# Four heads of scores side by side in one layer, and new orders of work around attention in both

### Which function is being tuned?

```python
# layer 0 (layer 1: the same without the mask `bias`, with b_Q, b_K, b_V, b_O added)
q = einsum('bfd,dnh->bfnh', layernorm(x), wq) * 32 ** -0.5      # 16 heads of 32
k = einsum('btd,dnh->btnh', ctx, wk)                            # 154 keys
v = einsum('btd,dnh->btnh', ctx, wv)
weights = softmax(einsum('btnh,bfnh->bnft', k, q) + bias)
x = x + einsum('bfnh,nhd->bfd', einsum('bnft,btnh->bfnh', weights, v), wo)
```

### What was edited?

- Layer 1: `quad` replaces `pair`. It issues the same products for four heads before the next of the four steps, into banks 2, 3, 4, 5 at once, and the fifth unit (`rest`) goes to bank 1 or 4. `body_quads` gives a new order on TensorE and ScalarE; the scores and exponentials of quad 0 of the next group are computed at the end of a body, between the projections.
- Layer 0: `pair` stays. `turn_max` moves behind the third projection; ScalarE's `high_queries(n, 3)` moves ahead of the wait for the reciprocals.
- Keys and values, both layers: each value product of four is issued as two halves after successive key products, in banks 4 and 5; the statistics and the scale of token group 1 are made there; the last clearing of `vb` touches half the elements.
- Loads: wv ahead of the first tokens; tokens of group 1 ahead of the masks.

```diff
+            token_scale(pool, layer, 1)                     # GpSimd, in the setup
...
             def ahead(g, b):
                 bias(g)
-                rstd(g + 1)
+                bias(g + 1)
...
+            def half_value(k):
+                v = k // 2
+                b, tail = v // 2, v % 2 == 1
+                if k % 2 == 0:
+                    pe.wait_ge(sem("v_in" if tail else "wv_in"), (layer + 1) * 16 * (4 * C if tail else 1))
+                    pe.wait_ge(sem("v_free"), layer * 4 + v + 1)
+                for c in (0, 1) if k % 2 == 0 else (2, 3):
+                    keys = ctx_b[:, b, c, :] if tail else ctx_sb[:, b, c, 0:KA]
+                    mm = pe.matmul(bank[4 + v % 2][:], keys, wv[:, c, :], start=(c == 0), stop=(c == C - 1),
+                                   skip_group_check=True)
...
             for u in range(B * QUADS):
...
-                if q == 1:
...
-                if q == 3:
...
+                if u >= 1:
+                    half_value(u - 1)
+            half_value(2 * QUADS - 1)
...
@@ dve_kv
+                if u == 3:
+                    token_stats(dve, layer, 1)
-                if u % QUADS == 1:
+                if u in (2, 6):
...
-                if u % QUADS == 3:
+                if u in (4, 7):
+                    b = u // 7
...
-                ms = dve.memset(vb[KB * j:KB * j + DUP, :, :, :], 0.0)
+                halves = vb[KB * j:KB * j + DUP, :, :, :].rearrange("p b q (h r n) -> p (b q) h r n", h=2, r=2)
+                ms = dve.memset(halves[:, :, :, j % 2, :], 0.0)
...
+        def quad_bank(q, j, last):
+            return bank[(2, 3, 4, 5, 1 if q == 0 or last else 4)[j]]
...
+            def quad(g, b, q, n=None, last=False):
+                G = layer * GROUPS + g
+                if q == 0:
+                    pe.wait_ge(sem("a_mh"), at(ATT, "a_mh", G, 1))
+                    pe.wait_ge(sem("o_free"), at(ATT, "o_free", G, 3))
+                    drained(G, 0)
+                else:
+                    drained(G, 5 * q - 1 if q == 1 or last else 5 * q)
+                if n is not None and q >= 2:
+                    pe.wait_ge(sem("qm_free"), at(ATT, "qm_free", layer * GROUPS + n, 10 if q == 2 else 14))
+                heads = [(j, slice(DH * j, DH * j + DH), slice(KA * j, KA * j + KA)) for j in range(4)]
+                for j, rows, cols in heads:
+                    pe.matmul(quad_bank(q, j, last)[:], kh[rows, b, q, cols], qh[rows, q, :], start=True, stop=False)
+                for j, rows, cols in heads:
+                    pe.matmul(quad_bank(q, j, last)[:], kh[rows, b, q, cols], ql[rows, q, :], start=False, stop=False)
+                for j, rows, cols in heads:
+                    pe.matmul(quad_bank(q, j, last)[:], kl[rows, b, q, 0:KA], qh[rows, q, :], start=False, stop=False)
+                for j, rows, cols in heads:
+                    pe.matmul(quad_bank(q, j, last)[:], sel[rows, j, q:q + 1].broadcast_to([DH, KA]), neg_max[rows, :],
+                              start=False, stop=True).then_inc(sem("sc_done"), 1)
...
+            def body_quads(g, b, n, bn_, nn):            # the branch with a next group
+                    turn(n, (0, 1), G)
+                    quad(g, b, 1)
                     turn(n, (2, 3))
+                    values(g, b, 0)
+                    queries(n, 0, before=G)
+                    rest(g, b, 1)
+                    shifts(n, bn_, 0, G)
+                    queries(n, 1)
+                    quad(g, b, 2, n)
+                    values(g, b, 1)
+                    rest(g, b, 2)
+                    shifts(n, bn_, 1, G)
+                    quad(g, b, 3, n)
+                    values(g, b, 2)
+                    queries(n, 2, before=G)
+                    rest(g, b, 3)
+                    shifts(n, bn_, 2, G)
+                    values(g, b, 3)
                     queries(n, 3)
                     shifts(n, bn_, 3)
                 spread_sums(g)
                 project_high(g, 0)
                 project_high(g, 1)
                 project_low(g, 0)
                 project_low(g, 1)
+                if n is not None:
                     turn_max(n)
+                project_high(g, 2)
+                project_low(g, 2)
+                if n is not None:
+                    quad(n, bn_, 0)
+                    rest(n, bn_, 0)
+                project_high(g, 3)
+                project_low(g, 3)
...
@@ body, layer 0: the end of it
                 project_low(g, 1)
-                if more:
-                    turn_max(n)
-                for t in (2, 3):
-                    project_high(g, t)
-                    project_low(g, t)
+                project_high(g, 2)
+                project_low(g, 2)
+                if more:
+                    turn_max(n)
+                project_high(g, 3)
+                project_low(g, 3)
...
@@ act_att
+            def scale_values(g, n):
+                if layer == 0 and n is not None:
+                    high_queries(n, 3)
                 for half in range(2):
                     cols = slice(GW // 2 * half, GW // 2 * half + GW // 2)
                     act.wait_ge(sem("a_rc"), at(ATT, "a_rc", G, half + 1))
                     act.activation(rch[:, cols], rc[:, cols], ACT.Copy).then_inc(sem("a_rh"), 1)
-                    if half == 0 and more:
+                    if layer == 1 and half == 0 and n is not None:
                         high_queries(n, 3)
...
@@ dve_att, ahead
                     if q == 0:
-                        stats(g + 1)
                         normalise(g + 1)
...
@@ loads
+                sp.dma_start(wv[:], w[1].rearrange("(p c) n -> p c n", c=C)).then_inc(sem("wv_in"), 16)
                 if layer == 0:
                     sp.dma_start(xr[:, 0:GT, :], x_tiles[:, 0:GT, :]).then_inc(sem("x_in"), 16)
-                sp.dma_start(wv[:], w[1].rearrange("(p c) n -> p c n", c=C)).then_inc(sem("wv_in"), 16)
...
+            sp.wait_ge(sem("x_in"), 16)
+            sp.dma_start(xr[:, GT:2 * GT, :], x_tiles[:, GT:2 * GT, :]).then_inc(sem("x_in"), 16)
             sp.wait_ge(sem("kv_over"), 4)
...
             load_masks(0, 0)
-            load_x(1)
             load_x(2)
```

More of the change, by code:

```diff
@@ L417, in pe_kv @@
         def pe_kv(pe, layer):
+            def half_value(k):
[8 more added lines that the diff above has]
+                                   skip_group_check=True)
+                if k % 2 == 1:
+                    mm.then_inc(sem("v_done"), 1)
             pe.wait_ge(sem("k_in"), (layer + 1) * 32)
@@ L556, in pe_att, with drained, turn @@
         def pe_att(pe, layer):
-            def turn(g, tiles):
+            def drained(G, units):
+                if layer == 0:
+                    pe.wait_ge(sem("a_ev"), at(ATT, "a_ev", G, units + 2))
+                else:
+                    pe.wait_ge(sem("p_done"), at(ATT, "p_done", G, units))
+            def turn(g, tiles, before=None):
                 G = layer * GROUPS + g
@@ L564, in turn @@
                         pe.wait_ge(sem("o_free"), at(ATT, "o_free", G, 2))
+                    if t == 0 and before is not None:
+                        drained(before, 5)
                     for c in range(C):
@@ L567, in turn, with queries @@
                     mm.then_inc(sem("a_tp"), 1)
-            def queries(g, q, chunks=range(C)):
+            def queries(g, q, chunks=range(C), before=None):
                 G = layer * GROUPS + g
@@ L575, in queries @@
                     pe.wait_ge(sem("qm_free"), at(ATT, "qm_free", G, u + 1))
+                    if before is not None and q in (0, 2):
+                        drained(before, (6, None, 16)[q])
                 for c in chunks:
@@ L580, in queries, with shifts @@
                     mm.then_inc(sem("qm_done"), 1)
-            def shifts(g, b, q):
+            def shifts(g, b, q, before=None):
                 G = layer * GROUPS + g
@@ L588, in shifts @@
                     pe.wait_ge(sem("qm_free"), at(ATT, "qm_free", G, u + 1))
+                    if before is not None and (q, t) in ((0, 0), (1, 1), (1, 2), (2, 0)):
+                        drained(before, {(0, 0): 7, (1, 1): 11, (1, 2): 12, (2, 0): 17}[q, t])
                     o = qm(u)
@@ L604, in turn_max @@
                 mm.then_inc(sem("a_mt"), 1)
[L606 to L610, removed]
             def pair(g, b, q, i, last=False):
@@ L631, in pair @@
                               start=False, stop=True).then_inc(sem("sc_done"), 1)
+            def quad(g, b, q, n=None, last=False):
[4 more added lines that the diff above has]
+                    drained(G, 0)
+                else:
+                    drained(G, 5 * q - 1 if q == 1 or last else 5 * q)
[11 more added lines that the diff above has]
+                              start=False, stop=True).then_inc(sem("sc_done"), 1)
             def rest(g, b, q, last=False):
                 G = layer * GROUPS + g
-                drained(G, 5 * q + 1 if last else 5 * q + 3)
```

(97 more changed lines are left out.)

### What does the profiler show before the change?

One profiled execution on the slowest core, in us unless ns is written; L12 is line 12 of the kernel. 1 busy time (PEld: TensorE's weight loads), 2 busy tenths in 40 slices (PEclk: granted clock), 3 DMA queues, 4 the chain that ended last, 5 costly groups with the idle time before them and its releaser, 6 DMA issues.

```text
span 2057.4 us, 25965 instructions
## 1 busy us (share of the span) xinstructions
PE 1799.0 (87%) x7070; PEld 941.5 (46%) x7071; DVE 1261.8 (61%) x2693; ACT 826.4 (40%) x1550; POOL 721.6 (35%) x656
## 2 busy tenths in 40 slices
PE   6599999999976589999998689999999987599997
PEld 4245544554443334444444345545555445444443
DVE  5867676767542979999987535544655334633343
ACT  3155445445543854454553233343333442211110
POOL 2155445544443036666667121211212023411111
PEclk9799999999987579999999889999999997599999
DMA  5100110000002199000001000000000007422220
GB/s 173 37 31 7 37 37 32 7 17 10 17 1 84 31 346 339 0 0 0 0 0 41 6 1 1 1 0 1 1 0 0 1 1 287 148 72 77 83 80 28
DMA packets 57215, 104.56 MB, mean 51 GB/s; under 512 B 14382, under 2 KB 18478, under 8 KB 55216
## 3 DMA queue, kind: packets, MB, share of 16 engines
q1 hardware_dynamic: 51456, 86.75, 12.5%
q0 software_dynamic: 5680, 16.85, 2.1%
HBM read 51.60 MB, written 53.82 MB: 51 GB/s over the span
## 4 chain that ended last, share of the span: by engine, by line
PE 64%; DVE 12%; issue 11%; POOL 6%; ACT 4%; DMA 1%; DVEq 0%; ACTq 0%; POOLq 0%; SPq 0%
PE bank L577 10%; PE bank L1590 7%; PE bank L1606 4%; DVE mtmp L903 3%; PE bank L1165 3%; PE bank L665 3%; PE bank L657 3%; PE bank L624 3%; PE bank L661 2%; PE bank L691 2%; PE bank L692 2%; PE bank L701 2%; PE bank L1149 2%; PE bank L1183 2%; PE bank L594 2%
## 5 line engine op out<-in xcount | busy, mean ns | idle before, releaser
L577 PE MATMUL bank<-xnT,wq 128*128 128x512 f32 x512 | 251.1, 625 | 4.2 <-DVE mtmp L903 1.5
L363 POOL TENSOR_TENSOR probs<-probs,mk_a 128x512 f32<-128x512 f32 x128 | 163.1, 1303 | 178.6 <-ACT probs L792 178.5
L577 PEld LDWEIGHTS bank<-xnT,wq 128*128 128x128 f32 x512 | 92.9, 195 | 124.7 <-issue 113.0
L1590 PE MATMUL bank<-w_in,mxT 128*128 x312 | 143.5, 603 | 2.1 <-DVE mxT L1656 2.1
L388 POOL TENSOR_TENSOR rcl<-rc,rch 128x256 fp32r<-128x256 f32 x32 | 23.3, 730 | 343.6 <-ACT rch L858 343.6
L657 PE MATMUL bank<-probs,va 128*32 128x512 f32 x512 | 126.9, 614 | 11.5 <-ACT probs L801 9.8
L879 DVE SCALAR_TENSOR_TENSOR ql<-bank,bq,qh 128x512 fp32r<-128x512 f32 x32 | 24.0, 751 | 180.3 <-ACT qh L777 179.3
L794 ACT ACTIVATE probs<-bank 128x512 f32<-128x512 f32 x160 | 87.8, 597 | 115.2 <-PE bank L630 87.0
L1323 DVE MATCH_REPLACE8 Wk<-m,Wk 128x512 f32<-128x512 f32 x192 | 128.3, 676 | 0.0
L792 ACT ACTIVATE probs<-bank 128x512 f32<-128x512 f32 x160 | 88.3, 596 | 92.9 <-PE bank L630 81.9
L661 PE MATMUL bank<-probs,one_a 128*32 128x512 f32 x512 | 125.2, 614 | 0.0
(11 more groups left out here) (253 smaller groups left out, 3935.3 us busy)
## 6 DMA issues: line engine op xcount, KB each, us to landing
sorted_tokens<-lb SPq DMA_DIRECT2D x3, 8514.0 KB, 48.5
x_res<-sorted_tokens SPq DMA_DIRECT2D x39, 258.0 KB, 2.7
sorted_tokens<-lb SPq DMA_DIRECT2D x1, 8772.0 KB, 57.7
x_res<-in_x SPq DMA_DIRECT2D x8, 1024.0 KB, 5.3
w_in<-in_w_in SPq DMA_DIRECT2D x8, 1024.0 KB, 15.0
w_down<-in_w_down SPq DMA_DIRECT2D x8, 512.0 KB, 15.5
mk_t<-in_mask SPq DMA_DIRECT2D x8, 308.0 KB, 2.9
wk<-in_wk SPq DMA_DIRECT2D x2, 1024.0 KB, 9.1
```

The source lines that it names most:

```text
L363: pool.tensor_tensor(pr[:, u % 10, :], pr[:, u % 10, :], (mk_a if j < 4 else mk_b)[:], ALU.add)\
L577: mm = pe.matmul(qm(u)[:], wq[:, c, P * q:P * q + P], xnT[:, c, :], start=(c == 0), stop=(c == C - 1), skip_group_check=True)
L1590: mm = pe.matmul(bank[2 + j][:], txT[:, j, P * c:P * c + P], w_in_sb[:, bass.ds(e * (C * D) + c * D, D)], start=(c == 0), stop=(c == C - 1))
```

### How fast was the old version?

| what | us |
|---|---|
| median of 3 runs | 2059.72 (2059.42 to 2060.37) |
| the profiled execution | 2059.15, span 2057.4 |
| TensorE (PE) busy in the span | 1799.0 (87%) |
| VectorE (DVE) / ScalarE (ACT) / GpSimd (POOL) busy | 1261.8 / 826.4 / 721.6 |
| TensorE's share of the chain that ended last | 64% |
| 0 to 100: keys and values of layer 0, first queries | PE busy 58.66 of 100 |
| 100 to 580: groups of layer 0 | PE busy 447 of 480 |
| 1120 to 1200: keys and values of layer 1, first queries | PE busy 57.12 of 80 |
| 1200 to 1680: groups of layer 1 | PE busy 466 of 480 |

### What happened to the run time?

Run time went down by 3.1%.

The changed kernel takes 1994.55 us (median of 4, 1992.39 to 1997.02), the kernel before 2059.57 in the same session: a ratio of 0.9689, 95% interval 0.9669 to 0.9708. That is 65 us less; the profiled execution has a span of 1990.8 us against 2057.4.

The account below looks back on a forecast made before the run. It took layer 1 to be bound by TensorE, so work taken from it there would come off the time nearly one for one. Sum: 40 - 4 + 12 + 8 = 56 us less, 2004 us, between 1984 and 2030.

Parts of the forecast that it names:

- main cause: Layer 1, bound by TensorE: four narrow head products side by side instead of two would halve their 104.6 us.
- the scores of layer 1: Head products in eight groups: a step of four heads at about 0.47 us instead of 0.86, 40 us less before waits.
- the groups of layer 0: Earlier ScalarE copy and later turn_max attack 20.0 and about 9 us of waits; 12 of the 29 us counted as gain.
- the two starts of attention: Halved clearing of vb and statistics made beside keys save about 4 us each in the two layers, 8 in the sum.
- The 2.5-fold overlap of the value products: Value products on four column strips cost 237 ns beside a duration of 598, so overlap is 2.5, not a clean multiple.
- waits on exponentials and maxima: Layer 1's new order: more room between a bank's filling and next use than seen needed; 4 us given back for waits.
- Its way to end slower: Four narrow products overlap no more than two; quads wait about 2 us, 32 times; layer 0 returns some: 2080 us; slower 0.04.
- The warning in the prediction that VectorE still holds a bank of the last shifts: Layer 0: VectorE's reciprocals still hold that bank, so only 12 of 29 us of waits were counted as gain.
- the warning that the tokens might stall VectorE: Start of layer 0: tokens of group 1, loaded behind the weights, may stall VectorE and take back some of the gain.

### Why the time fell by 65 us, and where the prediction was right and wrong

The prediction was 2004 us, 1984 to 2030, and faster; measured were 1994.55. Its direction and its main cause hold, but the terms of its sum don't: it forecast 36 us from the scores of layer 1, 12 from the groups of layer 0 and 8 from the two starts of attention, and between the two profiled executions these gave 31, 9 and 22 us, and the feed-forward stages, for which it had nothing, another 4. That its sum came within 10 us is partly luck, as misses of both signs cancel.

**Main cause: four heads side by side.** It said that layer 1 is bound by TensorE and that four narrow products would share the time of two. That is so, and it is the largest part: seven groups of layer 1 went from 455.5 to 428.0 us, and the last group gained some more, about 31 of the 66.6 us between the two profiled spans. With one product over all 128 rows put between the pairs of heads, and nothing else changed, the kernel took 2043.04 us, 48.5 more than the change; with one after each head 2189.95, slower than the kernel before. In the kernel split between the pairs a group of layer 1 took 68.1 us, against 61.2 with the change and 65.1 before it, although the new order and banks were in place. So they do not bring the gain; the heads standing next to each other do.

**Its size was too large, from a wrong reading of rows.** The prediction took one of the four steps of a quad for 0.86 us when its heads go in two pairs and for 0.47 when all four go together, and expected 40 us, 36 after new waits. Its figures do not give its sum: 104.6 us over 128 such steps are 0.82, and 128 x 0.39 are 50 us and not 40. The busy time of the four lines of the head products (104.6 us) counts overlap between one line and the next more than once: each product lasts 0.39 us while the next step starts 0.23 us later. A chain of four steps takes 1.13 us, and one chain fewer for a quad, with the change from narrow to full products around it, saves 1.25 to 1.31 us, as the two kernels with split quads show. That is 5.0 to 5.2 us a group. In the group behind 1458.2 us before and behind 1407.1 us after, TensorE's busy time fell by 4.8 us (63.35 to 58.60) and its idle time rose by 0.8, and 3.9 us a group were measured. The 2.5-fold overlap of the value products, from which the prediction took its discount, is of the same kind of reading, and four heads in fact cost no more than two.

**The waits were thought smaller than they are.** The prediction gave back 4 us for waits on exponentials and maxima. The two new waits in the trace, a quad for the maxima in its banks (4.0 us) and the transposes for the bank of the last projection (2.9), are 6.9 us in seven groups. Its way to end slower, a wait of about 2 us for each of 32 quads, did not come about: the longest wait of a quad for the maxima was 0.6 us. (Its 2080 us for it does not follow from its terms; 64 us of waits less the 12 and 8 of the other two give 2104.)

**Layer 0: 12 us expected, 9.3 measured** (10 to 13 in five other runs with the same code in these groups). The two moves there are `turn_max` behind the third projection and ScalarE's copy of the last queries ahead of its wait for the reciprocals. With both undone the kernel took 2008.45 us, 14 more than the change, of which 8 lie in the groups of layer 0. The later transposes of the maxima give their wait back (7.7 us before, none after). The warning in the prediction that VectorE still holds a bank of the last shifts came true in full: the wait for ScalarE's copy fell from 16.9 to 5.8 us, that for VectorE at the same place rose from 0.7 to 12.7. So by the waits the move of ScalarE's copy brought nothing, and no run undid it alone; the prediction had counted a part of it as gain.

**The starts of attention: 8 us expected, 21.8 in the profiled execution.** This term was sized too small and makes up for the quads' excess. In layer 1, keys and values gained 4.9 us and the first queries 7.5. Some 2.5 us of the latter are clock, and chance: the first queries' eight products behind the token transposes took 6.17 us before and 3.72 after. They stand in the chain of waits of the kernel after like this:

```profile
1131.22 1.97 PE bank L588 x8
1133.21 0.60 ACT xnT L868
1133.86 3.72 PE bank L601 x8
```

Over these eight products TensorE's granted clock was 0.60 before (1161.6 to 1167.8 us) and 1.00 after (1133.8 to 1137.6). The change does not decide that: in four other runs with the same code at this start (heads reordered in pairs, quads split in pairs and in single heads, the moves of layer 0 undone) they took 5.99 to 6.15 us and the first queries 35.6 to 35.8 instead of 33.3, in one (heads reordered one by one) 3.71 and 33.4, each time behind the same 5.9 us of waiting for the clearing of vb, which had been 7.9 before. So 10 to 12 us are the gain of layer 1's start. With the statistics of the second tokens put back, 7.1 of them are left (78.9 to 71.8 us); these belong to the value products in halves and the smaller clearing, which no run took apart, and 3 to 5 us to the statistics.

In layer 0 the gain is uncertain: the first maxima came at 86.9 us here, but at 91.1 and 92.2 in the two runs whose code differs only in the order of heads in layer 1, against 96.3 before, so that the change is worth 4 to 9 us there. With the statistics put back they came at 91.7: the warning that the tokens might stall VectorE came true, as it waited 4.2 us for them beside the keys, and the move brought nothing there that shows. In all, putting the statistics back cost 5 us.

**Left open.** The feed-forward stages, in which no instruction was changed, were 4.1 us shorter after the change (467.2 to 463.1), and 463.1 or 465 us in six other runs made from the changed kernel; the prediction had nothing for them. In the 20 us that begin 80 us into them the granted clock was 0.66 before, 0.82 after, and 0.64 in the kernel with the moves of layer 0 undone, which took 465.0 us. So the clock is a likely part of the difference; no run shows why it differs.

### What carries over to other kernels?

Products that use only 32 rows are paid by the chain, not by the product: gather all those that use different rows in one place, since a single product over all rows between them costs a whole further chain (1.25 to 1.31 us here). Before counting on such a gain, take the distance between starts from the timeline, as busy times of pipelined lines add up to more than the engine pays. When one wait on a line is removed, look for the second that ends just behind it, as VectorE's did behind ScalarE's in layer 0.

### What did the runs show of the hardware that was not expected?

- TensorE started products of different rows out of the order of issue. With all four steps of head 0 issued ahead of head 1, and so on, the trace has the four heads' first steps together at 1482.28 us, and the kernel took 1992.2 us, no more than with the steps interleaved. The Trainium skill, TensorE: Matmul & The Clock Gate, section Packing small matmuls, says of such products that they start and end strictly in order; here the measurement decides against it as far as the start goes, as 13 or more steps of 0.23 us in order would have taken 3 us, and the chain took 1.16 (1482.28 to 1483.44). The ends in the trace are modelled and say nothing on it.
- A change between products of 32 rows and products of 128 costs time of its own here. Behind such a change the first step is 0.34 us from the next, and the product behind a chain starts 0.31 to 0.32 us after the last step, where steps of one kind are 0.23 apart; a separate chain of four steps costs 1.25 to 1.31 us and not 0.93. The rows need not be the only cause: behind transposes over all 128 rows the changed kernel has a step of 0.32 us too (1468.51 to 1468.83).
- TensorE's granted clock fell although the engine was busy. With the quads split in pairs it was busy 65.50 of 68.10 us of a group, and with single heads 81.80 of 85.40, and the granted clock was 0.97 and 0.90. Products over all rows stand 0.43 us apart in the slow stretches (the level of 1.2 GHz) and 0.23 in the others (2.4 GHz); ahead of the fall at 1343 us stood four chains of one head each. With four heads together six groups ran at 1.00; no run shows what in the chains lowers the clock.
